# Routed rows transposed by DMA ahead of TensorE, with a stacked short down chunk and paired scatters

### Which function is being tuned?

```python
h = tok_ref(...)                       # a generated token mixer, then txt appended
h = h + attn_ref(layernorm(h), ...)    # causal latent attention
x = layernorm(h)                       # 8 x 384 = 3072 rows of 512
scores = softmax(x @ gate_weight.T)    # 8 experts, group-limited top 2
g = einsum('th,nfh->ntf', x, gate_w); u = einsum('th,nfh->ntf', x, up_w)     # F = 352
e = einsum('ntf,nhf->nth', silu(g) * u, down_w)
routed = einsum('nth,tn->th', e, wmat)                                       # 2 experts per row
shared = silu(x @ sh_gate_w.T) * (x @ sh_up_w.T) @ sh_down_w.T               # F = 704
h = h + routed + shared
```

### What does the change do?

Four things are done. (1) The short down chunk of the shared expert puts the low half of its activation on partitions 0 to 63 of the high tile, with the down weights held on both halves, so that one matmul over 128 partitions does two passes and the third is a matmul of 64. (2) The gathered rows go to one of four SBUF buffers and are transposed by a DMA on the SP queue into one of four others; TensorE's transposition and ScalarE's copy of it are gone, TensorE's order becomes gate, down of the tile before last, up, transposition of the last activation, and gathers run five tiles ahead. (3) Scatters alternate between two semaphores; one waits for its predecessor only where the expert changes, against a count in a small table that VectorE fills and GpSimd reads into a register. A second set of 128 padding rows keeps neighbouring tiles apart. (4) The last expert's weights come as eight DMAs on the ACT queue, one in each of the first eight tiles.

```diff
-                        rows = rows_of(m)
-                        a_high, a_low = (x[rows, m, t * P:(t + 1) * P] for x in (A_HIGH, A_LOW))
+                        a_high, a_low = (x[:, m, t * P:(t + 1) * P] for x in (A_HIGH, A_LOW))
                         at = 2 * SHARED0 + MCH * SP_COLS + m * D
-                        d_high, d_low = (WEIGHTS16[rows, at + part * NSH * BLK:at + part * NSH * BLK + D] for part in range(2))
-                        mm = passes(pe, PS[:, bank, :], a_high, a_low, d_high, d_low, m == 0, m == GCH - 1)
+                        d_high, d_low = (WEIGHTS16[:, at + part * NSH * BLK:at + part * NSH * BLK + D] for part in range(2))
+                        if m == HALF_M:
+                            pe.matmul(PS[:, bank, :], a_high, d_high, start=False, stop=False)
+                            pe.matmul(PS[:, bank, :], a_high[P // 2:P], d_low[P // 2:P], start=False, stop=False)
+                        else:
+                            mm = passes(pe, PS[:, bank, :], a_high, a_low, d_high, d_low, m == 0, m == GCH - 1)
...
-                    v.tensor_tensor(A_LOW[r, m, :], x, A_HIGH[r, m, :], ALU.subtract).then_inc(ff_lo, 1)
+                    low = A_HIGH[0:P // 2, m, :] if m == HALF_M else A_LOW[:, m, :]
+                    v.tensor_tensor(low, x, A_HIGH[r, m, :], ALU.subtract).then_inc(ff_lo, 1)
...
-            sp.wait_ge(ff_p, B * SH_UNITS)
-            sp.dma_start(big[:, SHARED0:SHARED0 + BLK], a["weights"][E - 1]).then_inc(s_nine, 16)
+            for t in range(3):
+                turn_rows(sp, t)
             store(7)
-
+            for t in range(3, SLOT_TILES):
+                turn_rows(sp, t)
+
+        def turn_rows(sp, t):
+            u = t % 4
+            sp.wait_ge(s_x[u], (t // 4 + 1) * 16)
+            if t == 0:
+                low_done(sp, SPLITS - 1)
+            if t == 2:
+                sp.wait_ge(ff_p, after(B - 1, MCH - 1))
+            if t == 3:
+                sp.wait_ge(ff_p, B * SH_UNITS)
+            if t >= 4:
+                sp.wait_ge(routed.up, t - 3)
+            sp.dma_start_transpose(XT16[u].rearrange("p (k x) -> p k x", k=2 * KC), X16[u]).then_inc(s_xr[u], 16)
...
+            past, last, same = EXPC[0:1, :, 0], EXPC[0:1, :, 1], EXPC[0:1, 1:, 2]
+            nc.vector.tensor_tensor(same, EXPT[0:1, 1:], EXPT[0:1, 0:SLOT_TILES - 1], ALU.is_equal).then_inc(did("same"), 1)
+            own()
+            nc.vector.scalar_tensor_tensor(LANDED[0:1, 1:], same, -16.0, lc("others")[0:1, 1:], ALU.mult, ALU.add).then_inc(did("landed"), 1)
...
             def slot(i, c):
                 wo = offset(pe, i, c)
-                if c % nb == 0:
-                    pe.wait_ge(m.xcopy, m.tile(i, c // nb + 1))
+                pe.wait_ge(x_sem[c % 4], (i + c // 4 + 1) * 16)
                 if m.from_(i, c, 2):
                     pe.wait_ge(m.silu, m.unit(i, c - 1))
                     pe.wait_ge(m.mul, m.unit(i, c - 1))
                 product(i, c, 0, wo)
+                if m.from_(i, c, 2):
+                    down(i, c - 2)
+                product(i, c, 1, wo)
                 if m.from_(i, c, 1):
                     turn_a(i, c - 1)
-                product(i, c, 1, wo)
-                if m.ends(i, c):
-                    turn_x(i, c // nb + 1)
-                if m.from_(i, c, 1):
-                    down(i, c - 1)
-
-            turn_x(0, 0)
+
             m.run(pe, slot, between)
+            down(m.turns, m.head - 1)
             turn_a(m.turns, m.head)
             down(m.turns, m.head)
...
+            def slot(i, c):
+                if m.from_(i, c, 2):
+                    copy_a(i, c - 2)
+                act.wait_ge(m.gate, m.unit(i, c + 1))
+                if m.from_(i, c, 2):
+                    act.wait_ge(m.low, m.unit(i, c - 1))
+                act.activation(SG[c % 2], PS[:, GB[c % 2], 0:F], ACT.Silu, scale=1 / (X_SCALE * W_SCALE)).then_inc(m.silu, 1)
+                if m.from_(i, c, 1):
+                    high(i, c - 1)
...
             def gather(i, t):
-                u = t % 2
-                if t >= 2:
-
-                    pool.wait_ge(routed.xturn, i * 2 + (t - 1))
+                u = t % 4
+                if t >= 4:
+                    pool.wait_ge(s_xr[u], (i + t // 4) * 16)
                 pool.tensor_copy(G_NUM[u], numbers(i, t)).then_inc(s_gi, 1)
-                pool.wait_ge(s_gi, i * 2 + (t + 1))
+                pool.wait_ge(s_gi, i * 4 + (t + 1))
                 pool.sem_inc(s_go, 1)
                 pool.indirect_dma_start(X16[u], None, x2_d, bass.IndirectOffsetOnAxis(ap=G_NUM[u][:, 0:1], axis=0)).then_inc(
                     s_x[u], 16)
 
             def scatter(i, t):
                 u = t % 2
-
-                if t >= 1:
-                    pool.wait_ge(s_add, (i * 2 + t) * 16)
-                pool.sem_inc(s_added, 1)
+                if t >= 2:
+                    pool.wait_ge(s_add[u], (i * 2 + t // 2) * 16)
                 pool.tensor_copy(S_NUM[u], numbers(i, t)).then_inc(s_si, 1)
-                pool.wait_ge(s_si, i * 2 + (t + 1))
-                pool.wait_ge(routed.y, i * 2 + (t + 1))
+                if 1 <= t < 3:
+                    pool.wait_ge(s_add[1 - u], (t + 1) // 2 * 16)
+                elif t >= 3:
+                    at = LANDED[0:1, t:t + 1] if isinstance(i, int) else LANDED[0:1, bass.ds(i * 4 + t, 1)]
+                    pool.wait_ge(s_add[1 - u], pool.value_load(at, min_val=16, max_val=16 * SLOT_TILES))
+                pool.wait_ge(s_si, i * 4 + (t + 1))
+                pool.wait_ge(routed.y, i * 4 + (t + 1))
                 pool.sem_inc(s_go, 1)
                 pool.indirect_dma_start(out_d, bass.IndirectOffsetOnAxis(ap=S_NUM[u][:, 0:1], axis=0), YO[u], None,
-                                        compute_op=ALU.add).then_inc(s_add, 16)
-
-            ahead = 3
+                                        compute_op=ALU.add).then_inc(s_add[u], 16)
...
+            if c < PIECES:
+                act.dma_start(big[:, SHARED0 + c * PIECE:SHARED0 + (c + 1) * PIECE], a["weights"][E - 1][:, c * PIECE:(c + 1) * PIECE]).then_inc(
+                    s_nine[c % 4], 16)
             k = c - NINE_FROM
             if 0 <= k < PIECES:
-                if k == 0:
-                    act.wait_ge(s_nine, 16)
+                act.wait_ge(s_nine[k % 4], 16 * (k // 4 + 1))
...
-        last = np.concatenate([np.zeros((P // 2, D), down.dtype), down.T[UCH * P:]], 0)
+        last = np.concatenate([down.T[UCH * P:]] * 2, 0)
```

More of the change, by code:

```diff
@@ L111 @@
 LATE, NLATE = columns([
-    ("ident", P), ("before", P), ("ones", P), ("rank_g", EG), ("rank_e", E), ("one_e", E), ("slot_tile", SLOT_TILES), ("token", NT), ("scan", E * NT), ("minus_half", NT), ("w_scale", 1),
+    ("ident", P), ("before", P), ("ones", P), ("rank_g", EG), ("rank_e", E), ("one_e", E), ("slot_tile", SLOT_TILES), ("others", SLOT_TILES), ("token", NT), ("scan", E * NT), ("minus_half", NT), ("w_scale", 1),
 ])
@@ L157, in late_table @@
         "rank_g": EG - np.arange(EG), "rank_e": E - np.arange(E), "one_e": 1.0,
-        "slot_tile": np.arange(SLOT_TILES), "token": np.arange(NT)[None, :] * P + p,
+        "slot_tile": np.arange(SLOT_TILES), "others": (np.arange(SLOT_TILES) + 1) // 2 * 16, "token": np.arange(NT)[None, :] * P + p,
         "scan": np.tile(np.arange(NT) > 0, E), "minus_half": -0.5, "w_scale": W_SCALE,
@@ L165, in pad_table @@
     pad = np.zeros((P, SLOT_TILES, 2), np.uint32)
-    pad[:, :, 0] = ROWS + np.arange(P)[:, None]
+    pad[:, :, 0] = ROWS + np.arange(P)[:, None] + np.arange(SLOT_TILES) % 2 * P
     return pad.reshape(P, -1)
@@ L664, in build @@
         GS, GT, GSEL = small(NT, EG), small(NT, EG), small(NT, EG)
+        LANDED = GS.rearrange("p t g -> p (t g)")[:, 0:SLOT_TILES].bitcast(I32)
         M01, TMAX = small(2, NT), small(NT)
@@ L673, in build @@
         SLOTS = small(SLOT_TILES, 2)
-        G_NUM = [small(2).bitcast(U32) for _ in range(2)]
+        G_NUM = [small(2).bitcast(U32) for _ in range(4)]
         S_NUM = [small(2).bitcast(U32) for _ in range(2)]
@@ L689, in build @@
         EXPC = cut(work, sc_at, SLOT_TILES, E)
-        X = [htile(0, 2), htile(0, 5)]
+        X = [cut(big, HT0 + slot_of(0, 2) * D + u * D, D) for u in range(4)]
+        XT = [XT[0], cut(work, x_at, D), cut(big, XT1_AT + 2 * D, D), XT[1]]
+        assert HT0 + slot_of(0, 2) * D + 2 * D == XT1_AT
         X16, XT16 = [x.bitcast(F16) for x in X], [x.bitcast(F16) for x in XT]
@@ L891, in gpsimd_prologue @@
             pool.wait_ge(s_zero, 1)
-            pool.dma_start(x2_d[ROWS:ROWS + P, :], WO.bitcast(F16)).then_inc(s_padz, 16)
-            pool.dma_start(out_d[ROWS:ROWS + P, :], WO).then_inc(s_padz, 16)
+            for at in (ROWS, ROWS + P):
+                pool.dma_start(x2_d[at:at + P, :], WO.bitcast(F16)).then_inc(s_padz, 16)
+                pool.dma_start(out_d[at:at + P, :], WO).then_inc(s_padz, 16)
             pool.dma_start(slots_d.rearrange("(p t) c -> p (t c)", p=P), a["pad"]).then_inc(s_slots0, 16)
```

(96 more changed lines are left out.)

### What did one profiled run look like?

How to read it: one execution, slowest core, us unless ns; L and a number is a source line. 1 busy time by engine, 2 the same in 40 slices (tenths; PEclk the granted TensorE clock), 3 DMA queues, 4 the chain that set the end, 5 groups by cost and what they waited for, 6 DMA issues and landing times.

```text
span 890.6 us, 19870 instructions
## 1 busy us (share of the span) xinstructions
PE 775.7 (87%) x7181; PEld 489.7 (55%) x7182; DVE 509.7 (57%) x927; ACT 366.0 (41%) x637; POOL 344.2 (39%) x356
## 2 busy tenths in 40 slices
PE   0007999879989999999999789999999999999993
PEld 0007998655455455564554446666666666666661
DVE  7997755786884756667744425453444444444441
ACT  4772423425225261443323324554444444444440
POOL 0036765051280030300267614444444545454441
PEclk9999999999999999999999999999999999999997
DMA  5011216134164051967524254454544444554442
GB/s 204 0 47 49 71 44 228 48 88 117 59 145 93 30 156 40 211 168 181 117 70 129 75 170 77 81 91 79 93 73 92 73 92 75 90 77 88 81 72 35
DMA packets 67645, 84.76 MB, mean 95 GB/s; under 512 B 37664, under 2 KB 37792, under 8 KB 66944
## 3 DMA queue, kind: packets, MB, share of 16 engines
q0 software_dynamic: 14080, 29.53, 19.0%
q1 hardware_dynamic: 41408, 31.42, 13.0%
q10 hardware_dynamic: 12096, 22.94, 9.6%
HBM read 48.43 MB, written 27.63 MB: 85 GB/s over the span
## 4 chain that ended last, share of the span: by engine, by line
PE 75%; DVE 12%; ACT 5%; issue 2%; POOL 2%; another core or an unknown queue 2%; DMA 2%; DVEq 0%; ACTq 0%; POOLq 0%
PE PS L2137 11%; PE PS L2139 11%; PE PS L2138 11%; PE PS L1101 8%; PE PS L1103 8%; PE PS L1102 7%; PE PS L607 7%; PE PS L2147 3%; PE PS L762 2%; PE PS L2169 2%; DVE big L1020 1%; DVE big L1457 1%; DVE work L1462 1%; PE PS L1314 1%
## 5 line engine op out<-in xcount | busy, mean ns | idle before, releaser
L2137 PE MATMUL PS<-big,work 128*128 x605 | 200.4, 331 | 3.7 <-ACT work L2215 2.4
L2139 PE MATMUL PS<-big,work 128*128 x605 | 200.8, 332 | 0.0
L2138 PE MATMUL PS<-big,work 128*128 x605 | 200.6, 332 | 0.0
L2256 DVE SCALAR_TENSOR_TENSOR work<-work,PS 128x352 f32<-128x352 f32 x55 | 28.7, 521 | 150.8 <-PE PS L2139 150.8
L2324 POOL DMA_INDIRECT out_dram<-work x55 | 88.2, 1604 | 59.4 <-DVE work L2294 49.0
L2215 ACT ACTIVATE work<-PS 128x1024 f16<-128x1024 f16 x55 | 56.3, 1023 | 86.0 <-PE PS L2147 86.0
L1706 POOL DMA_INDIRECT slots_dram<-work x48 | 50.1, 1043 | 84.8 <-DVE work L2053 62.5
L2137 PEld LDWEIGHTS PS<-big,work 128*128 128x128 f16 x605 | 59.2, 98 | 42.3 <-issue 7.2
L2139 PEld LDWEIGHTS PS<-big,work 128*128 128x128 f16 x605 | 59.2, 98 | 41.9 <-issue 0.6
L2138 PEld LDWEIGHTS PS<-big,work 128*128 128x128 f16 x605 | 59.1, 98 | 36.0 <-issue 0.6
L2311 POOL DMA_INDIRECT big<-x_dram,work x55 | 54.7, 995 | 46.6 <-POOL work L2308 44.8
(11 more groups left out here) (276 smaller groups left out, 1652.0 us busy)
## 6 DMA issues: line engine op xcount, KB each, us to landing
work<-in_weights ACTq DMA_DIRECT2D x31, 272.0 KB
work<-in_shared ACTq DMA_DIRECT2D x28, 256.0 KB, 3.3
big<-in_weights ACTq DMA_DIRECT2D x25, 272.0 KB, 3.3
x_dram<-big SPq DMA_DIRECT2D x24, 256.0 KB, 2.4
out_dram<-big SPq DMA_DIRECT2D x24, 256.0 KB, 4.6
big<-in_weights SPq DMA_DIRECT2D x1, 2176.0 KB, 10.3
big<-in_par SPq DMA_DIRECT2D x1, 1185.0 KB, 10.3
big<-in_c_real SPq DMA_DIRECT2D x1, 1024.0 KB, 5.5
```

The lines of the kernel that those rows point to most:

```text
L2137: pe.matmul(out, x_high, w_high, start=start, stop=False)
L2138: pe.matmul(out, x_high, w_low, start=False, stop=False)
L2139: return pe.matmul(out, x_low, w_high, start=False, stop=stop)
L2256: v.scalar_tensor_tensor(a, a, 1 / (X_SCALE * W_SCALE * W_SCALE), PS[:, UB[u], 0:F], ALU.mult, ALU.mult).then_inc(m.mul, 1)
```

### How fast was the old version?

| what | value |
|---|---|
| time, median of three | 885.98 us |
| the profiled execution, its span | 892.42 us, 890.6 us |
| TensorE busy over the span | 775.7 us (87%) |
| windows view, 430 to 520 us: TensorE busy, DMA share | 83.49 of 90 us, 0.39 |
| windows view, 700 to 800 us: TensorE busy, granted clock, DMA share | 99.93 of 100 us, 1.00, 0.48 |
| the same stretch: DVE, ACT, POOL busy | 41.94, 43.41, 46.98 us |
| timeline, last tile but one: scatter starts, the next copy of row numbers follows its landing | 873.48 us, 878.35 us |
| timeline, last scatter starts | 879.36 us |
| timeline, last shared down unit to first routed product: TensorE idle behind the first copy of transposed rows | 1.20 us |

### What was expected?

TensorE was taken to set the routed part's pace, busy 99.93 of 100 us, provided DMA keeps up. Gains of 24.8 + 1.2 + 4 + 2 = 32 us gave 854 us, taken as 855, 8 times in 10 between 848 and 871.

### Faster or slower?

Run time went down by 3.2%.

The kernel after takes 857.88 us (median of four runs, 855.21 to 858.43) against 885.24 us for the kernel before on the same chip; the ratio is 0.9683, 95% interval 0.9654 to 0.9713, so it is about 3.2% faster.

A forecast was written before the change was run, and what follows sets the result against it.

The forecast's parts named there:

- Transpositions off TensorE: Routed part: taking the transposition of rows off TensorE saves 0.45 us a tile, 24.8 us over 55 tiles.
- The claim that no other engine would be late: Routed part: the new order asks nothing late of other engines; a transposed activation's copy hides behind a whole gate product.
- The short down chunk: Shared expert: one matmul of 0.21 us less in 24 units, 5.0 us, counted as 4 because TensorE idles there.
- The join of the shared and the routed part: Head of the routed part: the 1.20 us that TensorE idles behind the first copy of rows goes away.
- The end of the kernel: Last scatter, held at 879.36 us until its predecessor had landed: without that wait, 2 us less.
- The forecast's 32 us: Whole kernel: total gain, 24.8 + 1.2 + 4 + 2 us.
- DMA keeps up: Routed part: a transposition takes nearer 1 us of the sixteen engines, with room at DMA share 0.48 in a 5.86 us tile.
- The forecast's slow side: Routed part: transpositions take the DMA engines 3.9 us each, a tile 6.9 us, kernel near 912 us; slower by over 0.5%: 0.06.
- The eight weight loads: Last expert's weights in eight DMAs: they move work that nothing waits for, so worth nothing.

### Why was the prediction right, and where it was not?

The main cause of the measured gain: TensorE sets the pace of the routed part, and the change takes 0.45 us a tile off it. The period of a tile went from 6.31 to 5.86 us over 55 tiles, and with eight TensorE transpositions a tile put back into the changed kernel, everything else left, it took 878.84 us, with a period of 6.31 us again. The forecast was 855 us in a range of 848 to 871; 857.88 us was measured.

- Transpositions off TensorE, forecast 55 x 0.45 = 24.8 us: the period agrees, 24.3 us over the 54 tiles behind the first, and putting them back cost about 22 us. The claim that no other engine would be late held in steady state: TensorE is busy 100.00 of 100 us in mid-stretch.
- The short down chunk, forecast 4 us: put into the kernel before alone it gave a ratio of 0.9945, 4.9 us (2.9 to 6.9). In the changed kernel part of it is absorbed: with the chunk unstacked there it took 858.10 us, by the ratios 3 us more, with intervals that overlap. The first routed product starts 79.0 us behind the start of GpSimd's chain of row numbers with either chunk, so that the last 1.9 us of the saving go into TensorE's wait at the join. The forecast added chunk and join as if they did not touch.
- The join of the shared and the routed part, where the forecast took away the 1.2 us that TensorE idles behind the first copy of rows: this step failed. In the kernel before with the stacked chunk TensorE takes 1.81 us from the end of the shared expert to the first routed product and waits 1.20 us more at the second, 3.0 us. In the changed kernel the first product waits 2.75 us for a transposition by DMA, which takes 3.59 us behind a gather of 3.41 us that ends only 0.8 us before the shared expert does; the product then runs at granted clock 0.51 and takes 1.63 us more, and 0.72 us are lost before the third gate product. Together, with the 0.15 us that the last matmul still counts, that is 5.2 us: 2.2 us lost instead of 1.2 gained. I had taken TensorE's transposition off the path and forgotten that a DMA of 3.6 us takes its place where no tile lies ahead to hide it.
- The end of the kernel, forecast 2 us gained by not waiting for the last scatter but one: the last scatter follows its result by 0.89 us instead of 2.78, 1.9 us; the new order at the end, with the down product of the tile before it in the way, makes the last down product start 4.93 us behind the last up product instead of 4.61, 0.3 us lost.
- The sum by these rows is 4.9 + 24.3 - 2.2 + 1.9 - 0.3 = 28.6 us, and 885.24 - 857.88 = 27.4 us was measured. The forecast's 32 us was too large by the join.
- "DMA keeps up", by an estimate of nearer 1 us of the sixteen engines for one transposition: mis-sized. In a kernel that left 51 of them out, the packets of the queue that carries them took 13.3% of 856.3 us, and in the changed kernel 22.8% of 856.7 us: 81.4 us more, so 1.60 us each. The Trainium skill ("Advanced Engine Details and Errata", section "X-Bar Transpose (TRN2)") says that transposing DMAs are as fast as regular ones; here the queue of the plain weight loads (q10) took 10.6% of 856.7 us for 25.17 MB, 0.95 us for the same 256 KB, so by packet time the trace does not agree. The loads of that queue are spread over the whole kernel, at other DMA shares, so the two sizes are not from like conditions.
- The larger miss is in what the paired scatters are for. The forecast gave them the end of the kernel alone. With every scatter again waiting for its predecessor the changed kernel took 893.75 us, ratio 1.0107, some 37 us more than with pairs and slower than the kernel before. With the same serial scatters, but the DMA transpositions left out from the fifth tile on, it took 857.37 us. So with the transpositions on the DMA engines (share 0.68 to 0.70 against 0.49) a scatter lands 5.5 us after its issue in the median instead of 4.7, a serial chain then needs 6.57 us a tile in the mean, and TensorE loses all that it gained. The forecast's slow side was engines filled by transpositions of 3.9 us each; that did not come, as one took 1.60 us and the share stayed below 0.8 in mid-stretch. The danger that the runs show is another, a landing that comes later, and the pairing keeps it off the path. The forecast did not see this chain: its time came out right since the change had the pairing too, and that part is luck.
- Why pairs are allowed only within an expert: the Trainium skill ("DMA: Bandwidth & Descriptors", section "Rules for kernel authors") says that an accumulating DMA reads its destination and writes it later, so that another access to the same bytes must wait for its semaphore. Tiles of two experts can hold the same row. No run here shows what happens without that wait.
- The eight weight loads, forecast as worth nothing: open. With one DMA of 2176 KB on the transpositions' queue two of four executions took 866 to 867 us and two 857 to 859; in the profiled one of 866.08 us TensorE waits 7.06 us for rows whose transposition was issued behind it.

### What carries over to other kernels?

Work moved from the engine that sets the pace to DMA is paid in landing times of all other transfers: list each chain that waits for a landing (here scatter behind scatter, each landing 4.8 us after its start in a tile of 6.31 us) and ask what it becomes at the new DMA share and the shorter period. Loosen such a chain, here by two scatters in flight where their rows can't meet, together with the move, or the move loses. And look at the first tile by itself: a prefetched DMA hides in steady state, while at the join its full latency, and a lowered clock behind the pause, stand on the path.

### What did the runs show of the hardware?

- A DMA transposition of 128 x 1024 fp16 from SBUF to SBUF cost 1.60 us of the sixteen engines and landed 4.7 us after its issue in the median; plain weight loads cost 0.95 us for the same 256 KB.
- Adding 256 KB scatters landed in 4.7 us (median) at a DMA share of 0.49 and in 5.5 us at 0.68 to 0.70; in the serial chain single ones held VectorE for 6.06 us from their start.
- Behind a pause of 2.75 us TensorE ran at granted clock 0.51 for 3.4 us. In four other kernels of this case the clock fell too, behind pauses of 2.29, 2.44, 2.66 and 2.86 us, in three of them only about 1 us after TensorE had started again. With the weights in one DMA it stayed at 1.00 behind a pause of 2.74 us, and in the kernel before behind one of 3.20 us; it also stayed there behind pauses of 0.75 and 1.20 us. So in these traces the length of the pause alone does not say whether the clock falls.
